# Eight expert tiles placed between the attention of the third and the fourth batch, and other batches routed in halves

### What is the reference?

```python
x = x + attention(layernorm(x))   # scores = (h*w_lhs) @ (h*w_rhs).T, softmax, times h; n, s, d = 4, 1024, 128
h = layernorm(x).reshape(4096, 128)
probs = softmax(h @ router_w.T)                  # 8 experts
topk_probs, topk_idx = top_k(probs, 2)           # made to sum to 1
y = sum over the token's two experts e of prob_e * (gelu(h @ w_fc[e] + b_fc[e]) @ w_proj[e] + b_proj[e])   # hidden 512
x = x + y
```

### What does the change do?

Tiles 0 to 7 are made in a block of their own (`run_block`) after the attention of the third batch (b = 2); the fourth batch's scores, but for its routing products, start behind the block's sixth `down`. The block waits for what the first eight tiles waited for before. Its buffers change: `biased` gets its own memory, and some exponentials of the fourth batch wait for results of the block that lie in the same memory. The second and the fourth batch are routed in halves, the third as a whole. The low part of the routed rows (`split_h2`) is partly made on GpSimd instead of VectorE, and the weights are split earlier. ScalarE changes from the exponential to the gelu and back once more.

```diff
+        IN_HALVES = (B - 3, B - 1)
-        ROUNDS = [... if b == B - 2 else (b * BT, (b + 1) * BT) ...]
+        ROUNDS = [... if b in IN_HALVES else (b * BT, (b + 1) * BT) ...]
...
+        def run_block(load_experts, step, lag):
+            load_experts(0)
+            for k in range(BLOCK):
+                step(k, k)
+            load_experts(NTILES)
+            for k in range(BLOCK, BLOCK + lag):
+                step(k, k % NB, in_block=True)
...
 # GpSimd
+            def split_h2(u):
+                b = u // 2
+                pool.wait_ge(h2hi_made, u + 1)
+                part = stage[:, b % 2, (u % 2) * TU:(u % 2 + 1) * TU, :].bitcast(F16)
+                pool.tensor_tensor(part[:, :, D:2 * D], h2[:, :, :], part[:, :, 0:D], ALU.subtract).then_inc(h2lo_made, 1)
+            def dispatch_beside_exps(b, first, exps):
+                for i, (of, n) in enumerate(exps):
+                    pool.wait_ge(exp_made, exp_at(of, n))
+                    dispatch(b, first + i)
+            def dispatch_beside_maxima(b, first, of, maxima):
+                for i, n in enumerate(maxima):
+                    pool.wait_ge(max_made, maxed_at(of, n))
+                    dispatch(b, first + i)
...
+            dispatch_beside_exps(0, 0, [(1, 11), (1, 12)])
+            scale(6)
+            scale(7)
+            scale_ln2(2)
+            low_part(6)
+            dispatch_beside_exps(0, 2, [(1, 13), (1, 14), (1, 15)])
+            dispatch_beside_maxima(0, 5, 2, (0, 2, 4))
+            gate_powers(1)
+            dispatch_beside_exps(0, 8, [(2, 0)])
+            split_h2(2)
+            dispatch_beside_exps(0, 9, [(2, 1), (2, 2), (2, 3)])
+            scale_ln2(3)
+            low_part(7)
+            dispatch_beside_exps(0, 12, [(2, 4), (2, 5), (2, 6), (2, 7)])
+            for i in range(4):
+                dispatch(1, i)
+            gate_powers(2)
+            for i in range(4, 8):
+                dispatch(1, i)
+            split_h2(3)
+            for i in range(8, SCATTERS):
+                dispatch(1, i)
+            scale_ln2(4)
+            scale_ln2(5)
+            gate_powers(3)
+            run_block(no_experts, step, 4)
+            dispatch_beside_maxima(2, 0, 3, range(8))
+            dispatch_beside_exps(2, 8, [(3, n) for n in range(8)])
...
 # TensorE, b == B - 1
+                    attend(b - 1, 14)
+                    attend(b - 1, 15)
+                    pe.wait_ge(w_split, PIECES)
+                    pe.wait_ge(wpr_in, 16)
+                    pe.wait_ge(table_made, 1)
+                    turn_slots(0, 0)
+                    pe.wait_ge(hrw_kept, b + 1)
+                    turn_slots(1, 1)
+                    run_block(load_experts, step, 0)
+                    pe.wait_ge(gelu_done, BLOCK - 1)
+                    score(b, 0)
+                    step(BLOCK, BLOCK % NB, in_block=True)
+                    pe.wait_ge(xT_made, BLOCK)
+                    score(b, 1)
+                    step(BLOCK + 1, (BLOCK + 1) % NB, in_block=True)
...
 # ScalarE, b == B - 1
+                    act.activation(table_ready[:, :], scale_down[:, 0:1], ACT.Gelu_apprx_tanh)
+                    act.wait_ge(table_made, 1)
...
+                    copy_xT(0, 0)
+                    copy_xT(1, 1)
+                    run_block(load_experts, step, 0)
+                    act.activation(table_ready[:, :], scale_down[:, 0:1], ACT.Exp)
...
 # VectorE
+            def end_batch(b):
+                add_attention(2 * b + 1)
+                add_logits(2 * b + 1)
+                steps(picks(ROUNDS_BY[b] - 1), 2 * K * E)
+                take_stats2(2 * b + 1)
+                take_moments2(2 * b + 1)
             for b in range(B):
+                if b == B - 1:
+                    end_batch(b - 1)
+                    dve.wait_ge(table_made, 1)
+                    run_block(load_experts, step, 3)
                 for n in range(8):
                     row_max(b, n)
...
+                    if b == B - 1:
+                        steps(second_table, 3)
```

More of the change, by code:

```diff
@@ L86, in preln_attention_moe @@
         assert HALF == 512 and TU == 4
-        ROUNDS = [(b * BT + half * TU, b * BT + half * TU + TU) if b == B - 2 else (b * BT, (b + 1) * BT)
-                  for b in range(B) for half in range(2 if b == B - 2 else 1)]
+        BLOCK = NB
+        IN_HALVES = (B - 3, B - 1)
+        ROUNDS = [(b * BT + half * TU, b * BT + half * TU + TU) if b in IN_HALVES else (b * BT, (b + 1) * BT)
+                  for b in range(B) for half in range(2 if b in IN_HALVES else 1)]
         ROUNDS_BY = [sum(stop <= (b + 1) * BT for _, stop in ROUNDS) for b in range(B)]
@@ L537, in later @@
             return not isinstance(i, int) or i >= least
-        def run_tiles(eng, load_experts, step, lag, ahead, between):
[L544 to L549, removed]
+        def run_block(load_experts, step, lag):
[5 more added lines that the diff above has]
+                step(k, k % NB, in_block=True)
+        def run_tiles(eng, load_experts, step, lag, ahead, between):
+            between(1)
+            load_experts(BLOCK)
+            for a in range(NB):
+                step(BLOCK + a, a)
             between(2)
@@ L566, in run_each_tile @@
         def run_each_tile(load_experts, step, lag, between):
-            for k in range(NTILES):
-                if k in (NB, 2 * NB):
+            for k in range(BLOCK, NTILES):
+                if k % NB == 0 and k <= 2 * NB:
                     between(k // NB)
@@ L655, in load @@
                 sp.dma_start(xs[a], slots[bass.ds(start, W), :].rearrange("(p h) r -> p h r", h=H)).then_inc(xs_in[a], 16)
+            for k in range(BLOCK):
+                load(k, k)
             run_tiles(sp, no_experts, load, 0, 0, more_dispatched)
@@ L847, in _ @@
[L847 to L860, removed]
+            pool.wait_ge(peak_made, 1)
@@ new lines, in _ @@
+            pool.partition_all_reduce(peaks[:, :], peak[:, :], P, RMAX).then_inc(peaks_made, 1)
+            scale(4)
+            scale(5)
+            scale_ln2(0)
+            for i in range(3):
+                low_part(i)
+            split_h2(0)
+            scale_ln2(1)
+            for i in range(3, EMPTY_PIECES):
+                low_part(i)
+            clear_empty()
+            for half in range(2):
+                store_empty(half)
+            gate_powers(0)
+            split_h2(1)
@@ L868, in give_back, with step @@
                                             in_=gated[a][h], in_offset=None).then_inc(returned[a], 16)
[L871 to L876, removed]
+            def step(k, a, in_block=False):
+                if k < BLOCK:
+                    in_block = True
+                if tile_there(k - 4, in_block):
+                    if tile_there(k, in_block):
                         pool.wait_ge(stepped, up_at(k))
                     give_back(k - 4, (k - 4) % NR)
+            run_block(no_experts, step, 4)
+            dispatch_beside_maxima(2, 0, 3, range(8))
+            dispatch_beside_exps(2, 8, [(3, n) for n in range(8)])
+            scale_ln2(6)
+            gate_powers(4)
+            for i in range(4):
+                dispatch(3, i)
+            scale_ln2(7)
+            for i in range(4, 6):
+                dispatch(3, i)
+            gate_powers(5)
+            for i in range(6, SCATTERS):
+                dispatch(3, i)
             run_each_tile(no_experts, step, 4, lambda group: None)
@@ L915, in exponent @@
                     act.wait_ge(av_done, attended_at(m - RING))
+                if b == B - 1:
+                    for tile in range(BLOCK):
+                        if tile * H * D // HALF == m % RING and n < RING:
+                            act.wait_ge(returned[tile], 16 * H)
                 act.activation(probT[:, m % RING, :], exp_source(n), ACT.Exp).then_inc(exp_made, 1)
@@ new lines, in step @@
+                if isinstance(k, int) and BLOCK <= k < BLOCK + 2:
+                    for t in (0, 1) if k == BLOCK else (2, 3):
+                        make_h2(2 * B - 1, t)
+                    if k == BLOCK + 1:
+                        high_h2(2 * B - 1)
+            for b in range(B):
+                if b == B - 1:
+                    act.wait_ge(small_in, 32)
+                    act.activation(table_ready[:, :], scale_down[:, 0:1], ACT.Gelu_apprx_tanh)
+                    act.wait_ge(table_made, 1)
+                    for t in range(2):
+                        make_h2(2 * b - 2, t)
+                    copy_xT(0, 0)
+                    copy_xT(1, 1)
+                    run_block(load_experts, step, 0)
+                    act.activation(table_ready[:, :], scale_down[:, 0:1], ACT.Exp)
+                if b == 1:
+                    split_weights(0)
+                    split_weights(1)
+                keep_again(b, 0)
+                if b == 1:
+                    split_weights(2)
+                keep_again(b, 1)
+                if 1 <= b < B - 1:
+                    make_h2(2 * b - 2, 0)
```

(266 more changed lines are left out.)

357 lines of the change are left out of this document (59 added, 298 removed).

### Where does the old version spend its time?

The page is one execution under the profiler, slowest core; times in us unless marked ns, Lnnn a source line. Parts: engine busy times, 40 slices in busy tenths (PEclk is TensorE's granted clock), DMA queues, the critical chain, the costliest instruction groups (busy, mean ns, idle before and its releaser), DMA issues.

```text
span 337.4 us, 7888 instructions
## 1 busy us (share of the span) xinstructions
PE 284.2 (84%) x2206; PEld 250.4 (74%) x2207; DVE 221.1 (66%) x890; ACT 194.4 (58%) x392; POOL 185.6 (55%) x247
## 2 busy tenths in 40 slices
PE   8989998889979997599979599999999999995000
PEld 3568896678858885388978499989999999995000
DVE  4668779697878789777989449644444454544055
ACT  3537385776267652566598557677777776761000
POOL 8012007082387706648878777777777755557300
PEclk9999999999999999899999989999999999999555
DMA  6940000003001100110521252153333221111398
GB/s 208 414 191 1 0 3 0 2 1 130 16 24 59 33 2 24 41 34 33 138 65 43 80 132 74 51 163 94 97 91 102 80 87 62 35 49 47 95 350 332
DMA packets 16948, 29.37 MB, mean 87 GB/s; under 512 B 3760, under 2 KB 12848, under 8 KB 16656
## 3 DMA queue, kind: packets, MB, share of 16 engines
q1 hardware_dynamic: 12080, 18.40, 17.0%
q0 software_dynamic: 4832, 10.53, 9.4%
HBM read 16.30 MB, written 12.62 MB: 86 GB/s over the span
## 4 chain that ended last, share of the span: by engine, by line
PE 48%; DVE 19%; issue 11%; POOL 9%; DMA 7%; ACT 2%; SPq 1%; POOLq 1%; DVEq 0%; ACTq 0%
PE av_ps L1295 13%; PE av_ps L1094 10%; DVE neg_piece L1402 6%; POOL slots L768 5%; PE sc_ps L1274 4%; PE sc_ps L1276 4%; PE sc_ps L1275 4%; DMA raw_proj<-results 4%; PE bank L1262 2%; POOL results L867 1%; DMA slots_in<-slots 1%; PE bank L1083 1%; DMA slots<-stage,slot 1%; PE sc_ps L1083 1%; PE bank L1079 1%
## 5 line engine op out<-in xcount | busy, mean ns | idle before, releaser
L867 POOL DMA_INDIRECT results<-prob,result_row x78 | 75.0, 961 | 32.1 <-PE sc_ps L1276 13.2
L768 POOL DMA_INDIRECT slots<-stage,slot x64 | 63.4, 990 | 41.7 <-DVE stage L1562 19.7
L1011 ACT ACTIVATE raw_fc<-sc_ps,bfc,scale_down 128x256 f32<-128x256 f32 x156 | 75.1, 570 | 2.1 <-PE sc_ps L1276 2.1
L1295 PE MATMUL av_ps<-raw_proj,raw_fc 128*128 x624 | 76.1, 276 | 0.1
L1295 PEld LDWEIGHTS av_ps<-raw_proj,raw_fc 128*128 128x128 f32 x624 | 72.9, 193 | 0.9 <-issue 0.3
L1094 PE MATMUL av_ps<-h_all,prob 128*128 128x137 f32 x512 | 72.3, 285 | 0.4 <-DVE lg_part L1433 0.4
L1094 PEld LDWEIGHTS av_ps<-h_all,prob 128*128 128x128 f32 x512 | 66.5, 190 | 4.2 <-DVE res L1430 1.9
L1731 DVE TENSOR_TENSOR h_all<-av_ps,bpr 128x256 f32<-128x256 f32 x39 | 16.6, 425 | 52.7 <-PE sc_ps L1276 50.0
L1274 PE MATMUL sc_ps<-h_all,wfc_hi 128*128 128x256 f16 x156 | 43.2, 277 | 1.4 <-ACT raw_fc L1011 1.3
L1003 ACT ACTIVATE h_all<-bank 128x512 f16<-128x512 f16 x39 | 23.2, 597 | 35.8 <-PE sc_ps L1276 34.3
L1275 PE MATMUL sc_ps<-h_all,wfc_hi 128*128 128x256 f16 x156 | 43.2, 277 | 0.0
(11 more groups left out here) (177 smaller groups left out, 526.2 us busy)
## 6 DMA issues: line engine op xcount, KB each, us to landing
slots_in<-slots SPq DMA_DIRECT2D x39, 132.0 KB, 2.4
raw_fc<-in_w_fc_dram SPq DMA_DIRECT2D x1, 2048.0 KB, 11.9
raw_proj<-in_w_proj_dram SPq DMA_DIRECT2D x1, 2048.0 KB, 16.0
raw_fc<-results SPq DMA_DIRECT2D x2, 1024.0 KB, 6.8
raw_proj<-results SPq DMA_DIRECT2D x2, 1024.0 KB, 11.4
out_dram<-res SPq DMA_DIRECT2D x4, 512.0 KB, 5.0
res<-in_x_dram SPq DMA_DIRECT2D x3, 512.0 KB, 5.8
results<-prob,result_row POOLq DMA_INDIRECT x78, 2.2
```

The costliest lines, as they stand in the source:

```text
L768: pool.indirect_dma_start(out=slots[:, :], out_offset=bass.IndirectOffsetOnAxis(ap=slot[:, n, k:k + 1], axis=0), in_=stage[:, b % 2, t, :] ...
L867: pool.indirect_dma_start(out=results[:, :], out_offset=bass.IndirectOffsetOnAxis(ap=result_row[a][:, h:h + 1], axis=0), in_=gated[a][h], ...
L1011: ins = act.activation(hid[:, a % NH, c, :], up_ps(a, c), ACT.Gelu_apprx_tanh, bias=bfc[:, e, c:c + 1], scale=scale_down[:, 0:1])
L1295: mm = pe.matmul(o, hid[:, a % NH, c, s], wpr[:, e, c, :], start=(c == 0 and h == 0), stop=(c == HC - 1), skip_group_check=True)
```

### How fast was the old version?

| | us |
|---|---|
| time, median of 3 runs (lowest to highest) | 340.03 (339.09 to 340.42) |
| the profiled execution | 339.18 |
| its span | 337.4 |
| TensorE busy | 284.2 (84%) |
| VectorE busy | 221.1 (66%) |
| ScalarE busy | 194.4 (58%) |
| GpSimd busy | 185.6 (55%) |

### What was predicted before the run?

TensorE leads where the change acts, but GpSimd's 32 scatters hold the block: some 19 us new wait, less 3.8 and perhaps half of 5.8, plus 2 to 4 and some low-clock time; net +17, 357 us, range 346 to 366.

### What happened to the run time?

The edit cost 9.1% of the run time.

The changed kernel takes 370.81 us (median of 9 runs, 368.97 to 372.49) against 339.66 us: a ratio of 1.091, 95% interval 1.0884 to 1.0936, 31 us slower. The forecast was slower, 357 us, with 366 as the upper end; the time lies above it.

A forecast was written before the change was run, and what follows sets the result against it.

The forecast's parts named there:

- the block's start: Early tiles wait for all 32 scatters in GpSimd's queue: start near 147 us, a new TensorE wait of some 19 us.
- the 127.6 us at which the forecast had TensorE free: TensorE, with two more attends (about 1.9 us) and one score less (0.8), has nothing to do after about 127.6 us.
- the two old waits: TensorE's waits at the fourth batch's start and for the third batch's slots: 3.8 us and perhaps half of 5.8 given back.
- the wait of 3.83 us for slots: TensorE's later wait for slots of the third batch, which the change wants to fill: 3.8 us given back.
- the 5.8 us at the fourth batch's start: TensorE's waits of 3.79, 1.46 and 0.51 us there: perhaps half given back, since VectorE has 24 table steps among eight maxima.
- a second start of the tiles and the function tables: Added: the tile pipeline starts a second time and ScalarE changes function table twice, 2 to 4 us in all.
- some clock: Added: some time at the low clock after TensorE's long new wait; no size given.

### Why the prediction had the direction and the cause right, and the size too small

**The main cause, and it was forecast.** The eight early tiles cannot start before all 32 scatters of the first two batches have landed, and GpSimd issues these one after another, at 1.26 us each, with its other work between them. The forecast put the block's start at 147 us by adding those durations; it was 148.2 us, 20.6 us after the 127.6 us at which the forecast had TensorE free, and that makes 20.6 of the 31 us. That this queue sets the start is shown by three runs. With the attention of the third batch ended 8.9 us earlier and the scatters left where they were, the kernel took 370.9 us, the same as the changed kernel's 370.81, and TensorE waited 13.07 us for slots. With 4.7 us of splits and low parts, and some waits, taken out of GpSimd's queue on top of that, the 32nd scatter and the block came 5.9 us earlier than in that run and the time fell to 365.59 us. With the second batch's scatters left out instead, the block came 10.3 us earlier than in it and the time fell to 360.46 us. In the kernel before, the same scatters ran beside the fourth batch's attention and ended at 157.7 us, 10 us before their first tile was turned, off the path.

**The landing.** From the start of the 32nd scatter to its landing the chain of waits shows 2.27 us, and the first turn follows 3.3 us later. The Trainium skill, in "DMA: Bandwidth & Descriptors", section "Anatomy of one DMA — SWDGE (gpsimd) path", puts a fixed cost of about 2.0 us on a DMA of this path, most of it the confirmation that the last byte has landed. The trace's 2.27 us agrees with that; how much of it is the confirmation no run shows.

**What the forecast did not see, and what cost nothing by itself.** It had TensorE free at 127.6 us. In the changed kernel the third batch's attention lasted until 145.4 us: VectorE makes the second batch's routing and the first table between its pieces, and TensorE waited 4.28 and 1.99 us for the fourth batch's low parts. GpSimd's queue is in the first of these waits too: VectorE itself stood still for 2.00 us, for a gate power that came behind twenty scatters.

```profile
127.33 0.17 DVE L1627 TENSOR_SCALAR gate_sum<-gate 128x4 f32<-128x4 f32 x1 [2.00 <-POOL gate L798]
```

The run with the low parts first shows that the drawn-out attention had no effect on the time, since the scatters end later still. So it was luck that leaving it out did not spoil the forecast of the block's start. VectorE's work does stand right behind them: without the second batch's scatters, and with the low parts first, the block started at 139.3 us, held by the first table (ready at 136.0 us), and not at 127.6. Relieving GpSimd alone would thus not have given the 20 us back.

**The step that failed: the two old waits were booked as gains.** The forecast let the wait of 3.83 us for slots vanish and half of the 5.8 us at the fourth batch's start. Neither went: booked at -6.7 us together, they came to +4.1.

- *The wait for slots moved to the fourth batch and grew.* Before, sixteen tiles lay between the last attention and the first tile that needs the fourth batch's slots, and only 0.34 us were waited there (the seventeenth tile's turn, then the eighteenth's):

```profile
221.24 0.40 PE L1262 MATMUL bank<-ident,slots_in 128*128 128x128 f16 x4 [0.34 <-DMA slots_in<-slots]
...
224.76 0.39 PE L1262 MATMUL bank<-ident,slots_in 128*128 128x128 f16 x4
```

  Eight of these tiles have been moved ahead, the routing of the fourth batch has not, and the seventeenth tile now waits 7.24 us. With the fourth batch's scatters left out and the last table made at once, that wait was gone and the kernel took 366.06 us, 4.8 us less; which of the two held the tile that run does not tell.
- *The start of the fourth batch waits at least as long as before*: 1.65 + 0.69 + 4.38 = 6.7 us against 0.51 + 1.46 + 3.79 = 5.8, of which the first two stood here:

```profile
130.85 0.50 PE L1070 MATMUL bank<-hT_hi,q_hi 128*128 128x512 f32 x1 [0.51 <-ACT again L906]
...
133.97 0.50 PE L1070 MATMUL bank<-hT_hi,q_hi 128*128 128x512 f32 x1 [1.46 <-ACT again L906]
```

  There are no products of the third batch left to fill it, and VectorE is still the engine that is behind, busy for 10.11 of the 11 us from 181 to 192. No run tested which of its work there matters; that the table's steps among the maxima hold it is only read from the trace, where they take about 4.5 of the 8.8 us from the end of the first maximum to that of the last step.
- *The clock after the waits.* Behind the 7.24 us wait the sixteen products of a tile take 3.03 us instead of 1.95, and the granted clock from that tile's turn to the next one, 249.85 to 255.75, is 0.55: nearly all of it at the lower of the two levels, 1.2 and 2.4 GHz. The Trainium skill, in "TensorE: Matmul & The Clock Gate", section "Part 1: The HAM clock gate (the "warmup" mystery)", states these two levels, the lower one after an idle stretch. The trace agrees: the slow products stand behind that wait, and the same products are back at 1.95 us a tile later.

```profile
252.89 3.03 PE L1217 MATMUL av_ps<-raw_proj,raw_fc 128*128 x16
255.75 0.39 PE L1186 MATMUL bank<-ident,slots_in 128*128 128x128 f16 x4
...
257.29 1.95 PE L1217 MATMUL av_ps<-raw_proj,raw_fc 128*128 x16
```

**The sum again.** Forecast: +19 for the block's start, -3.8 and -2.9 for the two waits, +2 to 4 for a second start of the tiles and the function tables, and some clock: +17. The traces of the two kernels give:

| us | forecast | measured |
|---|---|---|
| the block's start (148.2 less 127.6) | +19 | +20.6 |
| waits for slots (7.24 less 3.83 and 0.34) | -3.8 | +3.1 |
| the fourth batch's start | -2.9 | +1.0 |
| TensorE's other waits until the seventeenth tile's turn (7.05 less 3.66) | +2 to 4 | +3.4 |
| its busy time for the same work until there (80.65 less 80.05) | some clock | +0.6 |
| the seventeenth tile's turn to the next (5.90 less 3.52) | some clock | +2.4 |

The kernel before was busy for 81.15 us from 126.5 us to its seventeenth tile's turn; 80.05 is that less two attends (1.9) and with one score more (0.8), as the forecast counted them. The sum is 31.1, and the span grew by 31.0 us; from the eighteenth tile's turn to the end both kernels take 112.6 us. The two waits alone account for 10.8 of the 14 us by which the forecast fell short. The term of 2 to 4 us had the right size, but the function tables have no share in it that the trace shows: the two added loads, of 1.28 us each, stand at 134.7 and 176.0 us, where ScalarE was idle for 9.0 and 6.1 us afterwards. The parts are read from one execution each.

### What carries over to other kernels?

When work is moved ahead to fill a gap on the busiest engine, add up the queue of the engine that makes its inputs, item by item, from the first input to the last; here that queue, and not the work that was moved, gave the new start to within about 1 us. And ask what the moved work covered where it stood: the eight tiles had hidden the last batch's routing, and the gain booked from a wait that seemed to vanish came back with the opposite sign. Where two causes end close together, move one of them away alone; a 9 us earlier end of attention that changed nothing settled which of the two counted.

### What did the hardware show that was not expected?

Indirect scatters of 128 rows, one behind another, kept nearly one pace on GpSimd: about 0.96 us and a gap of 0.30 us, in the slots' scatters and the results' alike, before and after. The first behind other work took 1.03 to 1.12 us, and two in the kernel before took 1.27 and 1.31 us. Of the same split of 128 x 512 elements GpSimd needs 1.17 us and VectorE 0.69 us, and on GpSimd it stood in the queue that set the block's start. And half clock stretched the sixteen last products of an attention to 4.00 us where they take 2.12 at full clock. That had no effect on the time: in the run where they took 2.12 us TensorE only waited longer for slots, and the kernel took 370.9 us.
